# LoRA products of an attention and feed-forward layer placed in halves of the TensorE array

## The chip, the cores and the metric

The kernel runs on the 8 cores of one Trainium2 chip. Every core computes 1024 of the 8192 rows of the output, with no exchange between cores. The metric is the device time of the slowest core, in microseconds (us).

## The reference

One layer on x of shape (4, 2048, 4096), in float32:

```
h   = x + attention(layernorm(x))            # 32 query heads, 8 KV heads, head_dim 128
y   = layernorm(h)
out = h + y @ kernel + bias
        + (y @ A_eff.T) @ B_eff.T            # LoRA, rank 32, one adapter per 1024 rows
        + (y @ A_shared.T) @ B_shared.T      # shared LoRA, rank 32
A_eff = einsum('bn,nri->bri', gate, lora_A);  B_eff = einsum('bn,nor->bor', gate, lora_B)
```

`kernel` is 4096 x 4096. The two adapters of rank 32 stand side by side in the kernel as one of rank 64: `A_cat` (4096 x 64) and `B_cat` (64 x 4096).

## The kernel before, in words

Each core has its own instruction stream per engine, written out by hand; engines wait for one another on counting semaphores, and each engine takes its instructions in the written order. The earlier stages are layer norm and transposes, the projections K, Q, V with the attention interleaved, then the output projection (`wo_mm`, L824) with the second layer norm. At their end the normalized rows stand feature-major in `xn2[0]` and `xn2[1]`, one for each chunk of 512 rows.

The last stage is the feed-forward product. The output of a core is cut into 8 column blocks of 512 (`nb`) and 8 row tiles of 128 (`t`; tiles 0 to 3 are chunk 0, 4 to 7 chunk 1). Tile t accumulates in PSUM bank `cbank[t]` (psP0, psP1, psT, psO and the four banks of psS). One (nb, t) is 32 matmuls of 128x512 in four quarters (`ker_quarter`, L851), each on one buffer `kerb` of weights, which GpSimd's queue loads with a cast from float32 (L962, nine buffers, each reused after tile 7 has read it: `t_kq`), and then one LoRA matmul with 64 contracted rows (`lora_mm`, L857) that closes the accumulation and counts up `t_c`.

For nb = 0 the order on TensorE is: four quarters for tiles 0 to 3, then the A products `Ax = A_cat.T @ xn2[c]` (L873: 32 matmuls for chunk 0, then 32 for chunk 1, each with 64 columns of weights and output on 64 partitions of psS), then a wait for `Ax_bf` and for `B_cat`, `lora_mm` of tiles 0 to 3, and tiles 4 to 7 each with its own `lora_mm`. ScalarE copies each chunk's Ax to bf16 in `Ax_bf` (L490). For nb of 1 to 7, every tile in turn: wait until VectorE has emptied its bank (`v_out`), four quarters, one `lora_mm`.

VectorE adds bias to the residual tile `res` (L658), then the bank (L666), and counts up `v_out`; SyncE stores the tile (L309); ScalarE's queue loads the next residual tile (L480), eight buffers in turn. `B_cat` is loaded by two transfers: rows 0 to 31 by SyncE's queue from a bf16 scratch (L300), rows 32 to 63 by GpSimd's queue from float32, right behind weight block 3 (L966). Both queues have other transfers behind them: the store of the last row tile of h and the bias, and weight blocks 4 to 8.

Of the kernel before, what the change touches and what calls it, by code (L numbers as in the profile page):

```python
# [8 lines left out]
BF16 = mybir.dt.bfloat16  # L9
AF = mybir.ActivationFunctionType  # L10
# [3 lines left out]
D = 4096  # L14
NH = 8
NKC = 32
TOWN = 1024
CH = 512
# [10 lines left out]
OTHER_HEADS = [("K", 0), ("K", 1), ("Q", 0), ("V", 0), ("V", 1), ("Q", 1)]  # L29

LAG = 5


def head_groups(h):
# [52 lines left out]
def build_nc():  # L87
# [14 lines left out]
    lbst = nc.dram_tensor("lbst", [32, D], F32, kind="ExternalInput").ap()  # L102
    out = nc.dram_tensor("out", [TOWN, D], F32, kind="ExternalOutput").ap()

    s_xnew = nc.dram_tensor("s_xnew", [TOWN, D], F32, kind="Internal").ap()
    s_tmpb = nc.dram_tensor("s_tmpb", [32, D], BF16, kind="Internal").ap()
    ident = nc.inline_tensor(np.eye(128, dtype=ml_dtypes.bfloat16), name="ident").ap()

    def sb(name, shape, dt, off_kib):
        return nc.alloc_sbuf_tensor_at(name, shape, dt, offset=SBUF_BASE + int(off_kib * KiB)).ap()  # L110
# [26 lines left out]
    stats = sb("stats", [128, 128], F32, 200.5)  # L137
    asm = sb("asm", [128, 8], F32, 201.25)
    vf = [sb("vf0", [128, CH], BF16, 201.5), sb("vf1", [128, CH], BF16, 202.5)]
    Ax_bf = sb("Ax_bf", [64, TOWN], BF16, 201.5)  # L140

    wos = [sb(f"wos{i}", [128, D], BF16, off) for i, off in enumerate((168, 176, 184, 50, 136, 128, 144, 160))]
    xr = [sb(f"xr{i}", [128, D], F32, off) for i, off in enumerate((64, 80, 64, 80, 96, 32, 96, 32))]
    x2tm = sb("x2tm", [128, D], BF16, 152)
    kerb = [sb(f"kerb{i}", [128, D], BF16, off) for i, off in enumerate((192, 168, 176, 184, 50, 136, 128, 144, 160))]
    B_cat = sb("B_cat", [64, D], BF16, 100)
    bias_sb = sb("bias_sb", [128, D], F32, 32)
    res = [sb(f"res{i}", [128, 512], F32, 112 + 2 * i) for i in range(8)]

    psP = [nc.alloc_psum_tensor("psP0", [128, 512], F32).ap(), nc.alloc_psum_tensor("psP1", [128, 512], F32).ap()]  # L150
    psS = nc.alloc_psum_tensor("psS", [128, 2048], F32).ap()
# [5 lines left out]
    cbank = [psP[0], psP[1], psT, psO] + [psS[:, i * 512:(i + 1) * 512] for i in range(4)]  # L157
# [3 lines left out]
    A3 = A_cat.rearrange("p (kc r) -> p kc r", r=64)  # L161

    def x_buf(t):
        return t % 4 if t < 8 else t % 2
# [29 lines left out]
    with contextlib.ExitStack() as stx:  # L194
        sem = lambda nm: stx.enter_context(nc.semaphore(nm))
# [9 lines left out]
        d_xr = [sem(f"d_xr{i}") for i in range(8)]  # L205
        d_xnew = [sem(f"d_xnew{i}") for i in range(8)]
        d_ker = [sem(f"d_ker{i}") for i in range(9)]
        d_bcat = [sem("d_bcat0"), sem("d_bcat1")]
        d_bias = sem("d_bias")
        d_res = [sem(f"d_res{i}") for i in range(8)]  # L210
        d_out = [sem(f"d_out{i}") for i in range(8)]
# [8 lines left out]
        t_ax = sem("t_ax")  # L220
# [10 lines left out]
        a_ax = sem("a_ax")  # L231
# [11 lines left out]
        v_out = sem("v_out")  # L243

        def sync_prog(e):
            e.dma_start(out=idn[:, :], in_=ident).then_inc(d_idn, 16)
            e.dma_start(out=gate_b[:, :], in_=gate_bi).then_inc(d_gate, 16)

            for t in range(16):
                src = x_oth if t < 8 else x_own  # L250
                if t >= 4:
                    e.wait_ge(a_norm, t - 3 if t < 10 else t - 1)
                if t in (4, 5):
                    e.wait_ge(d_ring[t - 4], 16)
                if t == 6:
                    e.wait_ge(d_x[1], 32)
                if t == 8:
                    e.wait_ge(d_x[3], 32)
                e.dma_start(out=xb[x_buf(t)][:, :], in_=src[(t % 8) * 128:(t % 8 + 1) * 128, :]).then_inc(d_x[x_buf(t)], 16)

            e.wait_ge(t_grp, 32)
            for k in range(33):
                if k >= 2:
                    e.wait_ge(v_lora, k - 1)
                src = lat[k] if k < 16 else lbt[k - 16] if k < 32 else last
                e.dma_start(out=lraw[k % 2][:, :], in_=src).then_inc(d_lraw[k % 2], 16)
            e.wait_ge(v_lout, 2)
            e.dma_start(out=s_tmpb.rearrange("r (a c) -> (r a) c", a=4), in_=lout[:, :]).then_inc(d_tmp, 16)

            def load_xr(qt):  # L270
                e.dma_start(out=xr[qt][:, :], in_=x_own[qt * 128:(qt + 1) * 128, :]).then_inc(d_xr[qt], 16)

            def store_xnew(qt):
                e.wait_ge(v_wo, 8 * qt + 8)
                e.dma_start(out=s_xnew[qt * 128:(qt + 1) * 128, :], in_=xr[qt][:, :]).then_inc(d_xnew[qt], 16)

            e.wait_ge(t_grp, own_group(7, "V", 0) + 1)
            load_xr(0)
            load_xr(1)
            for qt in (0, 1):  # L280
                store_xnew(qt)
                e.wait_ge(a_norm, 17 + qt)
                e.wait_ge(d_xnew[qt], 16)
                load_xr(qt + 2)
            e.wait_ge(t_pt, 128)
            e.wait_ge(t_o, 32)
            load_xr(4)
            load_xr(5)
            store_xnew(2)
            store_xnew(3)  # L290
            for qt in (4, 5):
                store_xnew(qt)
                e.wait_ge(a_norm, 17 + qt)
                e.wait_ge(d_xnew[qt], 16)
                load_xr(qt + 2)
            store_xnew(6)
            e.wait_ge(a_norm, 23)
            e.wait_ge(d_xnew[6], 16)
            e.wait_ge(d_tmp, 16)
            e.dma_start(out=B_cat[0:32, :], in_=s_tmpb).then_inc(d_bcat[0], 16)  # L300
            store_xnew(7)
            e.wait_ge(a_norm, 24)
            e.wait_ge(d_xnew[7], 16)
            e.dma_start(out=bias_sb[:, :], in_=bias_b).then_inc(d_bias, 16)

            for idx in range(64):
                nb, t = divmod(idx, 8)
                e.wait_ge(v_out, idx + 1)
                e.dma_start(out=out[t * 128:(t + 1) * 128, nb * 512:(nb + 1) * 512],  # L309
                            in_=res[idx % 8][:, :]).then_inc(d_out[idx % 8], 16)  # L310
            for i in range(8):
                e.wait_ge(d_out[i], 128)

        def scalar_prog(e):
# [100 lines left out]
            for g in range(64):  # L415
                h, r = divmod(g, 8)
                n = g - LAG
                if g == 0:
# [52 lines left out]
            norm2(7)  # L471

            def load_res(idx):
                nb, t = divmod(idx, 8)
                if idx >= 8:
                    e.wait_ge(d_out[idx % 8], 16 * (idx // 8))
                else:
                    e.wait_ge(t_wo, 64)
                    e.wait_ge(d_xnew[t], 16)
                e.dma_start(out=res[idx % 8][:, :],  # L480
                            in_=s_xnew[t * 128:(t + 1) * 128, nb * 512:(nb + 1) * 512]).then_inc(d_res[idx % 8], 16)
# [5 lines left out]
                load_res(idx)  # L487
            for c in range(2):
                e.wait_ge(t_ax, c + 1)
                e.activation(Ax_bf[:, c * CH:(c + 1) * CH], psS[0:64, c * 512:(c + 1) * 512], AF.Copy).then_inc(a_ax, 1)  # L490
            for idx in range(8, 64):
                load_res(idx)

        def vector_prog(e):
# [95 lines left out]
            for g in range(64):  # L590
                n = g - LAG
                if n >= 0:
# [68 lines left out]
            for idx in range(64):  # L661
                if idx + 1 < 64:
                    add_bias(idx + 1)
                e.wait_ge(t_c, idx + 1)
                e.wait_ge(v_bias, idx + 1)
                e.tensor_add(res[idx % 8][:, :], res[idx % 8][:, :], cbank[idx % 8]).then_inc(v_out, 1)  # L666

        def tensor_prog(e):
            def ln_t(t, src):
# [122 lines left out]
            for g in range(64):  # L792
                h, r = divmod(g, 8)
                n = g - LAG
                proj_own(h, 3 * r)
# [58 lines left out]
                    op.then_inc(t_kq, 1)  # L854

            def lora_mm(nb, t):
                e.matmul(cbank[t], Ax_bf[:, t * 128:(t + 1) * 128], B_cat[:, nb * 512:(nb + 1) * 512],  # L857
                         start=False, stop=True).then_inc(t_c, 1)

            e.wait_ge(a_lt, 48)  # L860
# [7 lines left out]
                    ln_t(23, x2tm)  # L868
            e.wait_ge(v_lout, 3)
            e.wait_ge(a_lt, 64)  # L870
            for c in range(2):
                for kc in range(NKC):
                    op = e.matmul(psS[0:64, c * 512:(c + 1) * 512], A3[:, kc, :],  # L873
                                  xn2[c][:, kc * CH:(kc + 1) * CH], start=(kc == 0), stop=(kc == NKC - 1))
                op.then_inc(t_ax, 1)
            e.wait_ge(a_ax, 1)
            e.wait_ge(d_bcat[0], 16)
            e.wait_ge(d_bcat[1], 16)
            for t in range(4):
                lora_mm(0, t)  # L880
            e.wait_ge(a_ax, 2)
# [2 lines left out]
                    ker_quarter(0, t, q)  # L884
                lora_mm(0, t)
            for idx in range(8, 64):
                nb, t = divmod(idx, 8)
                e.wait_ge(v_out, idx - 7)
                for q in range(4):
                    ker_quarter(nb, t, q)  # L890
                lora_mm(nb, t)

        def gpsimd_prog(e):
            def load_slice(n, src):
# [60 lines left out]
            for j in range(32):  # L955
                if j == 0:
                    e.wait_ge(t_o, 32)
                elif j < 9:
                    e.wait_ge(t_wo, 56 + j)
                else:  # L960
                    e.wait_ge(t_kq, j - 8)
                e.dma_start(out=kerb[j % 9][:, :], in_=ker[j // 4, j % 4]).then_inc(d_ker[j % 9], 16)  # L962
                if j == 3:
                    e.wait_ge(a_norm, 23)
                    e.wait_ge(d_xnew[6], 16)
                    e.dma_start(out=B_cat[32:64, :], in_=lbst).then_inc(d_bcat[1], 16)  # L966

        with nc.Block() as block:
            @block.sync
# [75 lines left out]
```

## Time and profile before

| what | value |
|---|---|
| median of 3 runs | 1447.13 us (1447.06 to 1519.32) |
| profiled execution, its own time | 1448.93 us |
| its span on the slowest core (core 0) | 1447.4 us |
| spans of the 8 cores | 1439.5 to 1447.4 us |
| TensorE busy | 1369.5 us, 95% |
| VectorE, ScalarE, GpSimd busy | 606.5, 369.4, 91.5 us |
| granted TensorE clock, mean by core | 0.987 to 0.994 |

A span runs from a core's first to its last instruction; the execution's own time is the span and 1.5 us around it. Busy shares are averages over stages. The ends of matmul records are modelled: the records of neighbours in a stream overlap, so the distance from start to start is what one costs, and not its duration.

### The profile page before, as it was taken

What the parts mean: (1) busy time and instruction counts of PE and PEld (TensorE: products, weight loads), DVE (VectorE), ACT (ScalarE), POOL (GpSimd) and SP (SyncE); (2) the same over time, 40 slices, a digit from 0 to 9 for tenths busy, and PEclk for the clock granted to TensorE, in tenths of its full rate; (3) what the DMA queues carried; (4) which work ended last, traced back from release to release, by engine and by line L of the source; (5) the groups of instructions that cost most, each with busy time, mean ns of one, the idle gap of its engine ahead of it and who ended that gap; (6) DMA issues with size and microseconds to landing.
All of it is one profiled execution on the core that took longest, in us unless ns stands there. A gap on an engine that the chain in (4) does not pass through costs nothing.

```text
span 1447.4 us, 20476 instructions; the slowest of 8 cores (1439.5 to 1447.4 us)
## 1 busy us (share of the span) xinstructions
PE 1369.5 (95%) x7788; PEld 699.9 (48%) x7936; DVE 606.5 (42%) x867; ACT 369.4 (26%) x385; POOL 91.5 (6%) x141
## 2 busy tenths in 40 slices
PE   1669999998999999999999999999999999999999
PEld 1444554454555555555555555454444444444443
DVE  5561350021677776665555696731211111111111
ACT  3462431143333333333333346450000000000000
POOL 0000000011111110111100000010000000000000
PEclk9989999999999999999999999999999999999999
DMA  8989875499999998989984448799968477495410
GB/s 245 231 223 186 169 172 85 70 162 138 150 179 190 180 175 159 178 137 153 138 125 83 113 175 250 285 227 209 206 177 171 108 172 134 124 186 107 127 57 37
DMA packets 48142, 231.28 MB, mean 160 GB/s; under 512 B 5616, under 2 KB 5616, under 8 KB 34544
## 3 DMA queue, kind: packets, MB, share of 16 engines
q0 software_dynamic: 19632, 109.32, 50.6%
q1 hardware_dynamic: 19200, 103.86, 21.7%
q10 hardware_dynamic: 9216, 16.78, 4.4%
q8 instruction: 67, 1.10, 0.3%
q14 instruction: 27, 0.22, 0.0%
HBM read 305.44 MB, written 33.82 MB: 234 GB/s over the span
## 4 chain that ended last, share of the span: by engine, by line
PE 85%; DMA 9%; DVE 3%; issue 2%; ACT 1%; SPq 0%; DVEq 0%; POOL 0%; ACTq 0%; POOLq 0%
PE psP L689 36%; PE psS L851 15%; PE psP L851 7%; PE psP L824 4%; PE psT L765 4%; PE psS L752 4%; PE psO L777 4%; PE psT L851 3%; PE psO L851 3%; DMA xb<-x_oth 3%; DMA kerb<-ker 2%; PE psS L683 2%; DMA xr<-x_own 1%; DMA ring<-wv 1%; DVE stats L514 1%
## 5 line engine op out<-in xcount | busy, mean ns | idle before, releaser
L689 PE MATMUL psP<-xc,ring 128*128 128x512 bf16 x2472 | 574.1, 380 | 8.1 <-ACT xc L331 3.4
L689 PEld LDWEIGHTS psP<-xc,ring 128*128 128x128 bf16 x2560 | 245.0, 98 | 273.7 <-issue 4.9
L851 PE MATMUL psS<-kerb,xn2c 128*128 128x512 bf16 x1002 | 225.1, 379 | 1.2 <-issue 0.2
L556 DVE TENSOR_REDUCE asm<-psS 128x1 f32<-128x2048 f32 x64 | 146.5, 2289 | 90.3 <-PE psS L752 90.1
L412 ACT ACTIVATE P<-psS,asm 128x2048 bf16<-128x2048 f32 x64 | 125.9, 1968 | 169.8 <-DVE asm L556 148.4
L851 PEld LDWEIGHTS psS<-kerb,xn2c 128*128 128x128 bf16 x1024 | 97.6, 98 | 120.8 <-issue 7.5
L562 DVE COPY PT<-psT 128x1024 bf16<-128x1024 bf16 x128 | 88.4, 691 | 87.9 <-PE psT L765 87.9
L824 PE MATMUL psP<-wos,O_fm 128*128 128x512 bf16 x498 | 113.2, 379 | 2.4 <-DVE xr L610 1.7
L851 PE MATMUL psP<-kerb,xn2c 128*128 128x512 bf16 x501 | 112.8, 379 | 2.1 <-DMA kerb<-ker 1.5
L666 DVE TENSOR_TENSOR res<-res,psS 128x512 f32<-128x512 f32 x32 | 22.0, 688 | 171.8 <-PE psS L857 171.8
L683 PE MATMUL psS<-idn,xtm 128*128 128x128 bf16 x512 | 40.9, 253 | 53.7 <-ACT xtm L321 53.5
L514 DVE BATCH_NORM_STATS2 stats<-xb 128x6 f32<-128x512 f32 x128 | 77.4, 678 | 33.7 <-DMA xb<-x_oth 23.8
L765 PEld LDWEIGHTS psT<-idn,P 128*128 128x128 bf16 x1024 | 67.2, 98 | 32.5 <-issue 5.8
L765 PE MATMUL psT<-idn,P 128*128 128x128 bf16 x1024 | 78.0, 219 | 3.1 <-DVE PT L562 3.1
L851 PEld LDWEIGHTS psP<-kerb,xn2c 128*128 128x128 bf16 x512 | 48.8, 98 | 61.5 <-issue 5.1
L824 PEld LDWEIGHTS psP<-wos,O_fm 128*128 128x128 bf16 x512 | 49.2, 98 | 58.3 <-issue 3.3
L658 DVE TENSOR_TENSOR res<-res,bias_sb 128x512 f32<-128x512 f32 x64 | 43.8, 685 | 56.1 <-DMA bias_sb<-bias_b 37.1
L683 PEld LDWEIGHTS psS<-idn,xtm 128*128 128x128 bf16 x512 | 38.4, 116 | 56.8 <-issue 55.9
L321 ACT ACTIVATE xtm<-xb,stats 128x4096 bf16<-128x4096 f32 x16 | 60.8, 3800 | 12.1 <-DVE stats L507 9.5
L916 POOL DMA_DIRECT2D ring<-wq x48 | 42.7, 898 | 272.6 <-DMA ring<-wq 270.6
L851 PE MATMUL psT<-kerb,xn2c 128*128 128x512 bf16 x250 | 56.8, 379 | 0.3
L851 PE MATMUL psO<-kerb,xn2c 128*128 128x512 bf16 x251 | 56.7, 379 | 0.4 <-issue 0.2
(81 smaller groups left out, 868.5 us busy)
## 6 DMA issues: line engine op xcount, KB each, us to landing
ring<-wq POOLq DMA_DIRECT2D x64, 512.0 KB, 9.4
kerb<-ker POOLq DMA_DIRECT2D x32, 1024.0 KB, 24.3
xb<-x_oth SPq DMA_DIRECT2D x8, 2048.0 KB, 15.3
ring<-wk POOLq DMA_DIRECT2D x16, 1024.0 KB, 12.1
ring<-wv POOLq DMA_DIRECT2D x16, 1024.0 KB, 15.1
xb<-x_own SPq DMA_DIRECT2D x8, 2048.0 KB, 13.1
xr<-x_own SPq DMA_DIRECT2D x8, 2048.0 KB, 10.1
s_xnew<-xr SPq DMA_DIRECT2D x8, 2048.0 KB, 9.9
```

The lines of the kernel that those rows point to most:

```text
L321: e.activation(dst, src, AF.Identity, scale=st(t, 4), bias=st(t, 5)).then_inc(a_norm, 1)
L412: e.activation(P[n % 2][:, :], psS[:, :], AF.Exp, bias=nmx[n % 2], accum_out=sexp[n % 2]).then_inc(a_exp, 1)
L514: op = e.bn_stats(st(t, 16 + 6 * k, 6), xb[x_buf(t)][:, k * 512:(k + 1) * 512])
L556: e.tensor_reduce(nmx[n % 2], psS[:, :], AX.X, ALU.max, negate=True).then_inc(v_max, 1)
L562: e.tensor_copy(PT3[:, half * 8:(half + 1) * 8, (m % 2) * 128:(m % 2 + 1) * 128], psT3).then_inc(v_pt, 1)
L683: op = e.transpose(psL[:, g * 1024 + k * 128:g * 1024 + (k + 1) * 128], src[:, kc * 128:(kc + 1) * 128], idn[:, :])
L689: op = e.matmul(psP[gid % 2], w[:, kc * 128:(kc + 1) * 128], x[:, kc * CH:(kc + 1) * CH], start=(kc == 0), stop=(kc == NKC - 1))
L752: op = e.matmul(psS[:, c * 512:(c + 1) * 512], q, kk[:, (c % 2) * CH:(c % 2 + 1) * CH], start=True, stop=True)
L765: op = e.transpose(psTb[:, k * 128:(k + 1) * 128], P[m % 2][:, blk * 128:(blk + 1) * 128], idn[:, :])
L777: op = e.matmul(psO[:, 0:256], v[:, (blk % 8) * 128:(blk % 8 + 1) * 128], PT3[:, blk, :], start=(blk == 0), stop=(blk == 15))
L824: op = e.matmul(psP[w % 2], O_fm[:, hh * TOWN + qt * 128:hh * TOWN + (qt + 1) * 128], wos[cb][:, hh * 512:(hh + 1) * 512], start=(hh == 0) ...
L851: op = e.matmul(cbank[t], xt[:, kc * CH + (t % 4) * 128:kc * CH + (t % 4 + 1) * 128], kerb[j % 9][:, k * 512:(k + 1) * 512], start=(kc == ...
```

## The change

The A products of the two chunks alternate: for every block of 128 features one matmul of chunk 0 into partitions 0 to 63 of its bank and one of chunk 1 into partitions 64 to 127 of another bank (a column half of the array each). `Ax_bf` becomes 128 x 512, chunk 0 on partitions 0 to 63 and chunk 1 on 64 to 127. `B_cat` stands twice, on partitions 0 to 63 and on 64 to 127, so there are two more transfers, one behind each of the old ones on the same queues. A `lora_mm` of tiles 0 to 3 uses rows 0 to 63 of the array, one of tiles 4 to 7 rows 64 to 127. For nb of 1 to 7 the tiles go in the order 0, 4, 1, 5, 2, 6, 3, 7, and the two `lora_mm` of a pair are issued together behind the second tile's quarters; nb = 0 keeps its order. Waits, stores and residual loads follow the new order (`c_item`, `c_index`).

```diff
--- before.py
+++ after.py
@@ -29,6 +29,21 @@
 OTHER_HEADS = [("K", 0), ("K", 1), ("Q", 0), ("V", 0), ("V", 1), ("Q", 1)]
 
 LAG = 5
+
+
+
+TILES_FIRST = [0, 1, 2, 3, 4, 5, 6, 7]
+TILES = [0, 4, 1, 5, 2, 6, 3, 7]
+
+
+def c_item(idx):
+
+    nb, i = divmod(idx, 8)
+    return nb, (TILES if nb else TILES_FIRST)[i]
+
+
+def c_index(nb, t):
+    return 8 * nb + (TILES if nb else TILES_FIRST).index(t)
 
 
 def head_groups(h):
@@ -137,13 +152,13 @@
     stats = sb("stats", [128, 128], F32, 200.5)
     asm = sb("asm", [128, 8], F32, 201.25)
     vf = [sb("vf0", [128, CH], BF16, 201.5), sb("vf1", [128, CH], BF16, 202.5)]
-    Ax_bf = sb("Ax_bf", [64, TOWN], BF16, 201.5)
+    Ax_bf = sb("Ax_bf", [128, CH], BF16, 201.5)
 
     wos = [sb(f"wos{i}", [128, D], BF16, off) for i, off in enumerate((168, 176, 184, 50, 136, 128, 144, 160))]
     xr = [sb(f"xr{i}", [128, D], F32, off) for i, off in enumerate((64, 80, 64, 80, 96, 32, 96, 32))]
     x2tm = sb("x2tm", [128, D], BF16, 152)
     kerb = [sb(f"kerb{i}", [128, D], BF16, off) for i, off in enumerate((192, 168, 176, 184, 50, 136, 128, 144, 160))]
-    B_cat = sb("B_cat", [64, D], BF16, 100)
+    B_cat = sb("B_cat", [128, D], BF16, 100)
     bias_sb = sb("bias_sb", [128, D], F32, 32)
     res = [sb(f"res{i}", [128, 512], F32, 112 + 2 * i) for i in range(8)]
 
@@ -205,7 +220,7 @@
         d_xr = [sem(f"d_xr{i}") for i in range(8)]
         d_xnew = [sem(f"d_xnew{i}") for i in range(8)]
         d_ker = [sem(f"d_ker{i}") for i in range(9)]
-        d_bcat = [sem("d_bcat0"), sem("d_bcat1")]
+        d_bcat = [sem(f"d_bcat{i}") for i in range(4)]
         d_bias = sem("d_bias")
         d_res = [sem(f"d_res{i}") for i in range(8)]
         d_out = [sem(f"d_out{i}") for i in range(8)]
@@ -298,13 +313,14 @@
             e.wait_ge(d_xnew[6], 16)
             e.wait_ge(d_tmp, 16)
             e.dma_start(out=B_cat[0:32, :], in_=s_tmpb).then_inc(d_bcat[0], 16)
+            e.dma_start(out=B_cat[64:96, :], in_=s_tmpb).then_inc(d_bcat[2], 16)
             store_xnew(7)
             e.wait_ge(a_norm, 24)
             e.wait_ge(d_xnew[7], 16)
             e.dma_start(out=bias_sb[:, :], in_=bias_b).then_inc(d_bias, 16)
 
             for idx in range(64):
-                nb, t = divmod(idx, 8)
+                nb, t = c_item(idx)
                 e.wait_ge(v_out, idx + 1)
                 e.dma_start(out=out[t * 128:(t + 1) * 128, nb * 512:(nb + 1) * 512],
                             in_=res[idx % 8][:, :]).then_inc(d_out[idx % 8], 16)
@@ -471,7 +487,7 @@
             norm2(7)
 
             def load_res(idx):
-                nb, t = divmod(idx, 8)
+                nb, t = c_item(idx)
                 if idx >= 8:
                     e.wait_ge(d_out[idx % 8], 16 * (idx // 8))
                 else:
@@ -487,7 +503,7 @@
                 load_res(idx)
             for c in range(2):
                 e.wait_ge(t_ax, c + 1)
-                e.activation(Ax_bf[:, c * CH:(c + 1) * CH], psS[0:64, c * 512:(c + 1) * 512], AF.Copy).then_inc(a_ax, 1)
+                e.activation(Ax_bf[64 * c:64 * c + 64, :], psS[64 * c:64 * c + 64, c * 512:(c + 1) * 512], AF.Copy).then_inc(a_ax, 1)
             for idx in range(8, 64):
                 load_res(idx)
 
@@ -663,7 +679,7 @@
                     add_bias(idx + 1)
                 e.wait_ge(t_c, idx + 1)
                 e.wait_ge(v_bias, idx + 1)
-                e.tensor_add(res[idx % 8][:, :], res[idx % 8][:, :], cbank[idx % 8]).then_inc(v_out, 1)
+                e.tensor_add(res[idx % 8][:, :], res[idx % 8][:, :], cbank[c_item(idx)[1]]).then_inc(v_out, 1)
 
         def tensor_prog(e):
             def ln_t(t, src):
@@ -854,7 +870,8 @@
                     op.then_inc(t_kq, 1)
 
             def lora_mm(nb, t):
-                e.matmul(cbank[t], Ax_bf[:, t * 128:(t + 1) * 128], B_cat[:, nb * 512:(nb + 1) * 512],
+                rows = slice(64 * (t // 4), 64 * (t // 4) + 64)
+                e.matmul(cbank[t], Ax_bf[rows, (t % 4) * 128:(t % 4 + 1) * 128], B_cat[rows, nb * 512:(nb + 1) * 512],
                          start=False, stop=True).then_inc(t_c, 1)
 
             e.wait_ge(a_lt, 48)
@@ -868,14 +885,15 @@
                     ln_t(23, x2tm)
             e.wait_ge(v_lout, 3)
             e.wait_ge(a_lt, 64)
-            for c in range(2):
-                for kc in range(NKC):
-                    op = e.matmul(psS[0:64, c * 512:(c + 1) * 512], A3[:, kc, :],
+            for kc in range(NKC):
+                for c in range(2):
+                    op = e.matmul(psS[64 * c:64 * c + 64, c * 512:(c + 1) * 512], A3[:, kc, :],
                                   xn2[c][:, kc * CH:(kc + 1) * CH], start=(kc == 0), stop=(kc == NKC - 1))
-                op.then_inc(t_ax, 1)
+                    if kc == NKC - 1:
+                        op.then_inc(t_ax, 1)
             e.wait_ge(a_ax, 1)
-            e.wait_ge(d_bcat[0], 16)
-            e.wait_ge(d_bcat[1], 16)
+            for i in range(4):
+                e.wait_ge(d_bcat[i], 16)
             for t in range(4):
                 lora_mm(0, t)
             e.wait_ge(a_ax, 2)
@@ -884,11 +902,13 @@
                     ker_quarter(0, t, q)
                 lora_mm(0, t)
             for idx in range(8, 64):
-                nb, t = divmod(idx, 8)
-                e.wait_ge(v_out, idx - 7)
+                nb, t = c_item(idx)
+                e.wait_ge(v_out, c_index(nb - 1, t) + 1)
                 for q in range(4):
                     ker_quarter(nb, t, q)
-                lora_mm(nb, t)
+                if t >= 4:
+                    lora_mm(nb, t - 4)
+                    lora_mm(nb, t)
 
         def gpsimd_prog(e):
             def load_slice(n, src):
@@ -964,6 +984,7 @@
                     e.wait_ge(a_norm, 23)
                     e.wait_ge(d_xnew[6], 16)
                     e.dma_start(out=B_cat[32:64, :], in_=lbst).then_inc(d_bcat[1], 16)
+                    e.dma_start(out=B_cat[96:128, :], in_=lbst).then_inc(d_bcat[3], 16)
 
         with nc.Block() as block:
             @block.sync
```

## Rows read from the trace of the kernel before

**Rows 1.** The page: busy time, and the chain that ended last by engine and line.
```profile
PE 1369.5 (95%) x7788; PEld 699.9 (48%) x7936; DVE 606.5 (42%) x867; ACT 369.4 (26%) x385; POOL 91.5 (6%) x141
...
PE 85%; DMA 9%; DVE 3%; issue 2%; ACT 1%; SPq 0%; DVEq 0%; POOL 0%; ACTq 0%; POOLq 0%
```
**Rows 2.** Windows: length, busy (x count) by engine, clock, DMA share, GB/s.
```profile
948.00:982.00 34.00, 32.64 (x197) 16.61 (x198) 9.10 (x16) 13.27 (x11) 3.71 (x7) 1.00 0.98 190
989.30:1003.20 13.90, 13.90 (x65) 6.93 (x64) 1.29 (x2) 0.59 (x1) 0.00 (x0) 1.00 0.98 205
1062.00:1443.00 381.00, 379.01 (x1682) 163.25 (x1715) 66.46 (x103) 0.00 (x0) 10.07 (x19) 1.00 0.56 126
```
**Rows 3.** Chain of waits, around the A products: start, length, what.
```profile
942.69 3.45 PE psP L824 x16
...
948.41 33.73 DMA kerb<-ker
...
989.34 13.93 PE psS L873 x64
1003.27 0.54 PE psP L857 x2
1003.81 0.22 PE psT L857
1004.02 0.22 PE psO L857
1004.24 0.19 issue
1004.42 6.85 PE psS L851 x31
```
**Rows 4.** Chain of waits, one tile of the last stage.
```profile
1018.61 0.32 PE psS L857
1018.93 7.01 PE psS L851 x32
1025.94 0.32 PE psS L857
```
**Rows 5.** Line L873, the A products: duration min/median/max, starts, forms.
```profile
L873 PEld LDWEIGHTS psS<-xn2c,A_cat x64: 106/110/110, 989.3 to 1002.7; 128*64 128x64 bf16 x64
L873 PE MATMUL psS<-xn2c,A_cat x64: 379/379/403, 989.3 to 1002.9; 128*64 128x512 bf16 x64
```
**Rows 6.** Timeline, ScalarE's two copies of Ax.
```profile
996.46 0.59 ACT L490 ACTIVATE Ax_bf<-psS 64x512 bf16<-64x512 f32 x1 [20.05 <-PE psS L873]
1003.37 0.59 ACT L490 ACTIVATE Ax_bf<-psS 64x512 bf16<-64x512 f32 x1 [6.32 <-PE psS L873]
```
**Rows 7.** Timeline, TensorE (PE and its weight loads) around one LoRA matmul.
```profile
1018.23 0.38 PE L851 MATMUL psS<-kerb,xn2c 128*128 128x512 bf16 x1
1018.54 0.39 PE L857 MATMUL psS<-B_cat,Ax_bf 64*128 64x512 bf16 x1
1018.86 0.39 PE L851 MATMUL psS<-kerb,xn2c 128*128 128x512 bf16 x1
...
1018.54 0.09 PEld L857 LDWEIGHTS psS<-B_cat,Ax_bf 64*128 64x128 bf16 x1 [0.42 <-issue]
```
**Rows 8.** Timeline, issue of block 3, B_cat, blocks 7, 8 (GpSimd), B_cat (SyncE).
```profile
948.41 0.53 POOL L962 DMA_DIRECT2D kerb<-ker  x1 [1.20 <-PE psP L824]
951.96 0.51 POOL L966 DMA_DIRECT2D B_cat<-lbst  x1 [3.02 <-DMA s_xnew<-xr]
...
955.32 0.53 POOL L962 DMA_DIRECT2D kerb<-ker  x1 [1.20 <-PE psP L824]
957.04 0.53 POOL L962 DMA_DIRECT2D kerb<-ker  x1 [1.20 <-PE psP L824]
...
951.53 0.33 SPq L300 DMA_DIRECT2D B_cat<-s_tmpb  x1
```
**Rows 9.** DMA issues of blocks 3, 7 and 8 and of B_cat: us to landing last.
```profile
kerb<-ker POOLq DMA_DIRECT2D x1, 1024.0 KB, 33.7
kerb<-ker POOLq DMA_DIRECT2D x1, 1024.0 KB, 65.4
kerb<-ker POOLq DMA_DIRECT2D x1, 1024.0 KB, 70.5
B_cat<-lbst POOLq DMA_DIRECT2D x1, 256.0 KB, 33.1
B_cat<-s_tmpb SPq DMA_DIRECT2D x1, 256.0 KB, 7.9
```
**Rows 10.** Waits from 940 us on: in total, times, longest.
```profile
PE psP L851 <- DMA kerb<-ker: 1.5, 1, 1.5
```
**Rows 11.** Chain of waits, its last piece on core 0.
```profile
1444.34 0.69 DVE res L666
```

## The prediction

> **What bounds the kernel now.** I read the page first: TensorE is busy for 95% of the span and holds 85% of the chain that ended last; transfers hold 9% [rows 1]. Then the windows of the last stage, where all of the change lies: from 1062 to 1443 us TensorE is busy 379.01 of 381.00 us at granted clock 1.00, the 2.4 GHz level, with the DMA engines at 0.56 [rows 2]. So from there on what TensorE no longer does is taken off the end. Around the A products the DMA share is 0.98, and the chain goes through weight block 3 (issued 948.41, landed 982.14, where TensorE stood 1.5 us) before it returns to TensorE [rows 2, 3, 10]. There a new transfer can cost something. VectorE (42%), ScalarE and GpSimd have slack [rows 1].
>
> **Units.** A plain stream of 128x512 matmuls runs at 3.45 / 16 = 0.216 us each [rows 3]. One tile of the last stage takes 7.01 + 0.32 = 7.33 us [rows 4]; its 32 plain matmuls make 6.90, so the LoRA matmul costs 0.43 us, twice its stream time. The timeline shows why: 0.31 us from the last plain start to the LoRA start, 0.32 us from there to the next plain one, and the weight load starts together with its matmul where elsewhere it runs ahead [rows 7]. Each change between the full array and a row half thus costs 0.10 us.
>
> **Part 1, A products.** Before: 64 matmuls in 13.93 us, 0.218 each [rows 3, 5]. After: 32 pairs. If the two column halves run beside one another, a pair costs what one did, 6.97 us. No row shows two at once, so I bound the pair from both sides: 0.218 (fully beside) and 0.436 (one after the other). The weight load, 0.110 us for 64 columns [rows 5], is already hidden at 0.218, and two of them make 0.22: I take 0.22 per pair, 7.0 us, since the halves share neither weights nor bank.
> What was hidden behind it: chunk 0's copy on ScalarE (0.59 us, at 996.46) ran beside chunk 1's products; only chunk 1's copy (1003.37 to 1003.96) was seen, as 0.19 us of waiting before tile 4 at 1004.42 [rows 3, 6]. Now both sums end together. The products begin at 989.34 and end at 996.3; the copies run 996.4 to 997.0 and 997.0 to 997.6 (ScalarE is idle: 20.05 us before the first now [rows 6]). The chain row's end of the products is followed by ScalarE 0.10 us later, and tile 4's matmul starts 0.46 us after the copy, a change of shape included; without it I take 0.3, so the first LoRA matmul starts at 997.3, the four take three steps of 0.216, and tile 4 starts 0.32 later, at 998.3; by then the second copy is 0.7 us old. Against 1004.42: **6.1 us gained**, 0.9 less than the products alone save. If the pair took 0.436, this part would lose 0.9.
>
> **Part 2, pairs of B products.** In nb 1 to 7 there are 28 pairs. Two single ones cost 2 x 0.43 = 0.86. A pair changes shape once, 0.43, and the second adds d. Bounds for d: 0 (it starts with the first) and 0.216 (it follows it in the stream, as the four at 1003.27 to 1004.24 do in the same row half [rows 3]). Nearest is the weight load, 0.09 us [rows 7], which nothing hides here: the second's load comes behind the first's. I take d = 0.09: 28 x (0.43 - 0.09) = **9.5 us gained** (12.0 at d = 0, 6.0 at d = 0.216: even without any overlap half of the changes of shape go). The eight of nb = 0 keep their order and cost.
>
> **Part 3, the two new transfers.** On SyncE's queue 256 KB more go out behind the one issued at 951.53; such a one took 7.9 us to land [rows 8, 9]. Engines are at 0.98 there and move 190 GB/s [rows 2], so the bytes are worth 256 KB / 190 GB/s = 1.3 us of everybody's time, and block 3, on which TensorE stands, lands between 0 and 1.3 us later. I take 1.0: **1.0 us lost**. Its issue, 0.33 us, is ahead of the store of the last rows of h, which waits for VectorE anyway. On GpSimd's queue the new one stands behind block 3 and the old B_cat transfer, ahead of blocks 4 to 8. Block 3 landed at 982.1, the old one at 951.96 + 33.1 = 985.1 [rows 8, 9]: the queue serves in order, and the piece took 3.0 us. The new one lands at about 988 to 989.5; the first LoRA matmul wants it at 997.3: hidden by 8 us. Blocks 4 to 8 land up to 4.3 us later. Block 7 (955.32 + 65.4 = 1020.7, so 1025) is wanted by the fourth quarter of nb = 1, at about 998.3 + 4 x 7.33 + 3 x 1.7 = 1033; block 8 (1027.5, so 1032) for nb = 2, at about 1086 [rows 8, 9]. Hidden; without that cover it would cost the 4.3.
>
> **Part 4, order and end.** A bank of nb is free when VectorE has emptied it; the tile that waits comes at least 4 places later, over 29 us, and an addition takes 0.69 [rows 11], so the held-back count of a pair's first tile delays nobody on TensorE. Only the last pair shows: both banks close together, and VectorE adds them one after the other. The chain ends with one addition [rows 11]; now two, plus a second store beside the first: **0.8 us lost**.
>
> **Sum.** 6.1 + 9.5 - 1.0 - 0.8 = 13.8 us, 1.0%. The profiled execution's 1448.93 becomes 1435.1; it lies 1.8 above the median, so the median 1447.1 becomes **1433.3**.
>
> **A rule against the change.** In the rows the weight load of the next A product, same rows of the array and same columns, runs ahead of the product in flight: 0.218 per product with loads of 0.110 [rows 5]. The Trainium skill (TensorE: Matmul & The Clock Gate, section "Part 3: Packing small matmuls — row/col tiling") says that a weight load overlaps a matmul in flight only where their row groups differ; two column halves have the same rows. By that the A pairs would gain nothing, while the B pairs, of different rows, would. The trace speaks against the strict form, since the loads overlapped in equal row groups; no row shows it for two column halves.
>
> **Rivals.**
> - *B pairs do not overlap, A pairs do.* d = 0.216: 6.1 + 6.0 - 1.0 - 0.8 = 10.3, **1436.8**. For it: the four LoRA matmuls in one half follow at 0.216 [rows 3]. Against: those share one half. 10%.
> - *A pairs do not overlap, B pairs do.* -0.9 + 9.5 - 1.0 - 0.8 = 6.8, **1440.3**. For it: both halves stream from the same 128 rows. 7%.
> - *The change does not do what it says*: neither overlaps. -0.9 + 6.0 - 1.0 - 0.8 = 3.3, **1443.8**. 6%.
> - *Slower: the weight load of one column half waits for the other half's product.* A product then costs its load and the product's full record, 0.110 + 0.379 = 0.489 us [rows 5]; 64 make 31.3 instead of 13.93, 17.4 lost against the rival before: 6.8 - 17.4 = -10.6, **1457.7**. It decides from (13.93 + 6.8) / 64 = 0.324 us per product on. Against it: today's loads run ahead of products in flight. 3%. The skill's rule named above is its harsher reading.
> - *B_cat lands late.* If GpSimd's queue shared its time among blocks 4 to 8, the new transfer could land as late as block 8, 1027.5 [rows 9]; TensorE would stand up to 30 us: **1463**. It is slower than before from a landing at 997.3 + 13.8 = 1011 on. Against it: landings in order. 4%.
>
> **The numbers.** The forecast, both overlapping, has 70%: from 6.1 + 12.0 - 0.7 = 17.4 gained (1429.7) to 10.3 (1436.8). To that comes what executions differ by: the profiled one lay 1.8 above the median. The range 1428.5 to 1442.5 takes in the two rivals with one kind of overlap and leaves out 13% of cases above and a few per cent below. With 2% as what a measurement tells from no change, faster needs under 1418.2 (it would take twice what these products cost at all): 1%. Slower needs over 1476.1, beyond both slow rivals: 2%. Within: 97%.
>
> **What would show it.** In the profile after: 32 pairs of A products in about 7 us (14 says no overlap, over 20 the slow rival); starts of the two LoRA matmuls of a pair 0.0 to 0.1 us apart and a pair of tiles in 14.66 - 0.34 = 14.3 us (14.45 says d = 0.216); tile 4 of nb = 0 starting 9.0 us after the first A product (15.1 now), with a stand of 1 us for ScalarE's first copy in it; a stand of 2 to 3 us before the quarter of block 3; no stand at B_cat; two additions at the end. The forecast fails if a pair of any kind takes longer than two single ones, or if a later weight block becomes a wait.

## The result, and the profile after

The changed kernel takes 1431.98 us in the median of four runs; three of them lie between 1431.84 and 1432.11. Against the kernel before the ratio is 0.9895, 95% interval [0.9866, 0.9924]: 1.05% faster, 15.2 us of 1447.1. Forecast was 1433.3. (Some runs of both kernels fell into a slower state, in which the cores of one die or of both have a lower granted clock; all ratios leave them out.)

| profiled execution | before | after |
|---|---|---|
| own time | 1448.93 us | 1431.84 us |
| span of the slowest core | 1447.4 us (core 0) | 1430.2 us (core 3) |
| first A product, slowest core | 989.3 us | 988.8 us |
| from there to the end of that core's span | 458.1 us | 441.4 us |

The third and fourth rows say where the time came from: in this pair of executions all but 0.6 us of it lies behind the first A product. On all eight cores that stretch is 458.0 to 458.2 us before and 441.3 to 441.4 after, while its start differs from core to core by 8 us. So I read every kernel below by this stretch, which tells tenths of a microsecond apart where whole times don't. The stretch gained 16.7 us and whole times 15.2, so over the runs some 1.5 us were lost ahead of it.

The page of the changed kernel, busy time and the chain that ended last by engine (compare [rows 1]):

```profile
PE 1362.0 (95%) x7936; PEld 697.4 (49%) x7936; DVE 604.2 (42%) x867; ACT 369.5 (26%) x385; POOL 92.0 (6%) x142
...
PE 90%; DMA 4%; DVE 3%; ACT 1%; issue 1%; DVEq 0%; SPq 0%; ACTq 0%; POOLq 0%
```

TensorE holds still more of the chain. Its chain of waits around the A products on core 3 (start, length, what; L890 is what L873 was, L867 was L851, L874 was L857, L506 was L490) answers to [rows 3]:

```profile
988.76 7.07 PE psS L890 x64
...
995.88 0.04 ACT Ax_bf L506
995.92 0.57 issue
996.49 0.60 ACT Ax_bf L506
997.09 0.04 issue
997.13 0.59 PE psP L874 x2
997.72 0.22 PE psT L874
997.94 0.22 PE psO L874
998.15 7.01 PE psS L867 x32
```

The 64 A products take 7.07 us where they took 13.93, 0.221 a pair. The copies of Ax are now on the chain, which they weren't before. Tile 4 starts 9.39 us behind the first A product (15.08 on core 0 before).

One pair of tiles of nb = 1, the same view (compare [rows 4]):

```profile
1027.48 7.01 PE psP L867 x32
1034.49 6.91 PE psS L867 x32
1041.40 0.32 PE psP L874
1041.72 0.00 PE psS L874
```

and its LoRA products in TensorE's timeline (start, length, operation), beside the plain matmul ahead of them (compare [rows 7]):

```profile
1041.02 0.38 PE L867 MATMUL psS<-kerb,xn2c 128*128 128x512 bf16 x1
1041.33 0.39 PE L874 MATMUL psP<-B_cat,Ax_bf 64*128 64x512 bf16 x1
1041.34 0.39 PE L874 MATMUL psS<-B_cat,Ax_bf 64*128 64x512 bf16 x1
...
1041.33 0.09 PEld L874 LDWEIGHTS psP<-B_cat,Ax_bf 64*128 64x128 bf16 x1 [0.42 <-issue]
1041.33 0.09 PEld L874 LDWEIGHTS psS<-B_cat,Ax_bf 64*128 64x128 bf16 x1
```

The second product of the pair starts 0.01 us behind the first and adds 0.00 to the chain; the weight loads of both (PEld) start at the same time. A pair of tiles takes 7.01 + 6.91 + 0.32 = 14.24 us instead of 14.66. The only wait of a TensorE matmul for another engine or a transfer behind 900 us:

```profile
PE psP L874 <- ACT Ax_bf L506: 1.3, 1, 1.3
```

There is none for VectorE, for B_cat or for a weight block on this core. On four others TensorE stands 0.6 to 1.0 us for weight block 3. The stretch adds up: 28 x 0.42 = 11.8 from the pairs, 5.7 from the A part, 0.7 lost to the second addition at the end, 16.8 against 16.7 measured.

### The profile page after: what moved, and what is told of

The parts are those of the page before. It is cut to its first block, busy times and chain, and to the rows that moved or that the text cites. A ratio compares the mean times of both kernels' runs of the same rounds, so it can differ in the third digit from the quotient of the medians.

```text
span 1430.2 us, 20628 instructions; the slowest of 8 cores (1421.8 to 1430.2 us)
## 1 busy us (share of the span) xinstructions
PE 1362.0 (95%) x7936; PEld 697.4 (49%) x7936; DVE 604.2 (42%) x867; ACT 369.5 (26%) x385; POOL 92.0 (6%) x142
## 4 chain that ended last, share of the span: by engine, by line
PE 90%; DMA 4%; DVE 3%; ACT 1%; issue 1%; DVEq 0%; SPq 0%; ACTq 0%; POOLq 0%
PE psP L705 37%; PE psS L867 15%; PE psP L867 8%; PE psP L840 7%; PE psT L781 4%; PE psT L867 4%; PE psO L867 4%; PE psS L768 4%; PE psO L793 4%; DMA xb<-x_oth 3%; PE psS L699 2%; DVE stats L530 1%; ACT xtm L337 1%; DMA ring<-wk 1%; PE psS L890 0%
## 5 line engine op out<-in xcount | busy, mean ns | idle before, releaser
L705 PE MATMUL psP<-xc,ring 128*128 128x512 bf16 x2560 | 588.6, 381 | 2.8 <-ACT xc L347 2.8
L867 PE MATMUL psS<-kerb,xn2c 128*128 128x512 bf16 x1024 | 226.3, 379 | 0.0
L867 PEld LDWEIGHTS psS<-kerb,xn2c 128*128 128x128 bf16 x1024 | 99.9, 98 | 121.0 <-issue 1.1
L867 PE MATMUL psP<-kerb,xn2c 128*128 128x512 bf16 x512 | 113.6, 379 | 0.0
L867 PEld LDWEIGHTS psP<-kerb,xn2c 128*128 128x128 bf16 x512 | 48.8, 98 | 59.9 <-issue 3.2
L682 DVE TENSOR_TENSOR res<-res,psP 128x512 f32<-128x512 f32 x16 | 11.0, 686 | 141.0 <-PE psS L874 141.0
L867 PE MATMUL psT<-kerb,xn2c 128*128 128x512 bf16 x256 | 57.1, 380 | 0.0
L867 PE MATMUL psO<-kerb,xn2c 128*128 128x512 bf16 x256 | 57.1, 379 | 0.0
```

Source lines behind the costliest of these rows:

```text
L705: op = e.matmul(psP[gid % 2], w[:, kc * 128:(kc + 1) * 128], x[:, kc * CH:(kc + 1) * CH], start=(kc == 0), stop=(kc == NKC - 1))
L867: op = e.matmul(cbank[t], xt[:, kc * CH + (t % 4) * 128:kc * CH + (t % 4 + 1) * 128], kerb[j % 9][:, k * 512:(k + 1) * 512], start=(kc == ...
```

## The experiments

The theory: two products in different halves of the array run at the same time, each change between the full array and halves costs 0.10 us, and the rest is what the waits around them take or give. The rivals: the B pairs save only changes of shape; alternating banks or the order of the tiles is enough; the new transfers cost time.

| kernel | first A product to end, by core | ratio to before [95%] |
|---|---|---|
| before | 458.0 to 458.2 | 1 |
| changed | 441.3 to 441.4 | 0.9895 [0.9866, 0.9924] |
| e1 A pairs only | 452.5 to 452.7 | 0.9971 [0.9958, 0.9984] |
| e2 B pairs only | 446.1 to 446.2 | none |
| e3 same half | 453.7 to 453.8 | 0.9978 [0.9968, 0.9988] |
| e4 full rows with zeros | 440.0 to 440.2 | 0.9880 [0.9864, 0.9896] |
| e5 loads threefold | 441.4 to 441.6 | 0.9901 [0.9880, 0.9922] |
| e6 first block in another order | 439.0 to 439.1 | 0.9880 [0.9862, 0.9897] |
| e7 groups of four | 435.6 to 435.8 | 0.9852 [0.9836, 0.9867] |
| e8 as e7, loads later | 435.6 to 435.7 | 0.9844 [0.9818, 0.9869] |
| e9 changed, again | 441.3 to 442.1 | 0.9893 [0.9859, 0.9926] |

The second column is each core's span less the start of the A products in its chain of waits, in the one profiled execution of each kernel. In e9 six cores have 441.3 to 441.5; on the other two the time behind the last matmul is 0.7 us longer.

### One part alone: e1 and e2

e1, against the changed kernel:

```diff
-TILES = [0, 4, 1, 5, 2, 6, 3, 7]
+TILES = [0, 1, 2, 3, 4, 5, 6, 7]
...
-                if t >= 4:
-                    lora_mm(nb, t - 4)
-                    lora_mm(nb, t)
+                lora_mm(nb, t)
```

> The changed kernel with the A products in column halves, but the tiles in their old order and each LoRA product behind its own tile. Both theories are read from the first A product to the end of the core's span: 458.1 us before, 441.5 after. Theory (two products in different halves run at the same time): the 64 A products take 7.07 us as in the changed kernel, tile 4 starts 9.4 us behind the first of them, every later tile takes 7.33, so about 452.5 us from the first A product to the end, and about 1441.5 us in all. Rival (the gain is mostly the B pairs' fewer changes of shape, and the A part gives back in its waits what it saves): over 455 us and over 1444.

The stretch is 452.5 to 452.7 us, 5.5 less than before, and the ratio 0.9971 is 4.2 us. The theory's numbers stand (452.5 us for the stretch). The A part gives 5.5 us and not the 6.9 that its products save.

e2, against the changed kernel:

```diff
-            for kc in range(NKC):
-                for c in range(2):
+            for c in range(2):
+                for kc in range(NKC):
```

> The changed kernel with the A products one chunk after the other again (each chunk still in its column half), the B products in pairs. Theory: A products 13.93 us, tile 4 some 15 us behind the first of them; the two LoRA products of a pair start 0.01 us apart and a pair of tiles takes 14.24 us; one addition more at the end (0.7): about 447 us from the first A product to the end, about 1436 us. Rival (order and pairing save only a change of shape): the second LoRA product 0.216 behind the first, 14.45 us for a pair of tiles, about 453 us and 1442.

No ratio of whole times came of it; the profiled execution took 1438.64 us. Its stretch is 446.15 us, 12.0 less than before. Expected was 447. The pairs are as foreseen; the rest is the A products, whose chain on core 3 shows 13.10 us and not 13.93:

```profile
990.85 13.10 PE psS L890 x64
```

The timeline where chunk 0 ends and chunk 1 begins says why. The first two rows are neighbouring windows of 0.2 us in the middle, with as many matmuls as overlap the window; in a single stream of one half there are three, as in the third row, from a window 0.6 us later:

```profile
996.85 0.84 PE L890 MATMUL psS<-xn2c,A_cat 128*64 128x512 bf16 x6
...
997.07 0.84 PE L890 MATMUL psS<-xn2c,A_cat 128*64 128x512 bf16 x6
...
997.74 0.81 PE L890 MATMUL psS<-xn2c,A_cat 128*64 128x512 bf16 x3
```

Six at once is two streams, so the first products of chunk 1 run beside the last ones of chunk 0, although they stand behind them in the program. 13.93 - 13.10 = 0.83 us is four products.

### Is it the halves: e3

```diff
-                    op = e.matmul(psS[64 * c:64 * c + 64, c * 512:(c + 1) * 512], A3[:, kc, :],
+                    op = e.matmul(psS[0:64, c * 512:(c + 1) * 512], A3[:, kc, :],
...
-                rows = slice(64 * (t // 4), 64 * (t // 4) + 64)
-                e.matmul(cbank[t], Ax_bf[rows, (t % 4) * 128:(t % 4 + 1) * 128], B_cat[rows, nb * 512:(nb + 1) * 512],
+                rows = slice(0, 64)
+                e.matmul(cbank[t], Ax_bf[rows, t * 128:(t + 1) * 128], B_cat[rows, nb * 512:(nb + 1) * 512],
```

`Ax_bf` and ScalarE's copies go back to 64 partitions with it.

> The changed kernel with its order, but all A products in columns 0 to 63 (alternating banks) and all LoRA products in rows 0 to 63. Theory (the overlap comes from the halves): A products 0.218 us each, 13.93; both copies of Ax seen behind them; the second LoRA product of a pair 0.216 behind the first, 14.45 us for a pair of tiles; about 454.3 us from the first A product to the end, some 1443.5 us. Rival (alternating banks is enough for products to run beside one another, or the gain is the order of the tiles): 441.5 us and 1432.

Chain of waits of core 4, the A products and a pair of nb = 1:

```profile
990.38 13.73 PE psS L890 x63
...
1042.71 6.91 PE psS L867 x32
1049.62 0.32 PE psP L874
1049.93 0.22 PE psS L874
```

(The chain has 63 of the 64 A products, as the copy of chunk 0 waits for the 63rd.) With the same order and the same banks, but one half, a product costs 0.218 again and the second LoRA product 0.22 instead of 0.00. The rival that banks or order are enough falls. What is left of the gain, 458.1 - 453.7 = 4.4 us, is what fewer changes of shape give (28 x 0.21 = 5.9) less the copies now seen and the second addition.

### Is the 0.43 us the change of shape: e4

The LoRA products use all 128 rows; the 64 rows of Ax that belong to the other chunk are zero.

```diff
-    Ax_bf = sb("Ax_bf", [128, CH], BF16, 201.5)
+    Ax_bf = sb("Ax_bf", [128, TOWN], BF16, 201.5)
...
+            e.memset(Ax_bf[64:128, 0:CH], 0.0).then_inc(v_zero, 1)
+            e.memset(Ax_bf[0:64, CH:2 * CH], 0.0).then_inc(v_zero, 1)
...
-                rows = slice(64 * (t // 4), 64 * (t // 4) + 64)
-                e.matmul(cbank[t], Ax_bf[rows, (t % 4) * 128:(t % 4 + 1) * 128], B_cat[rows, nb * 512:(nb + 1) * 512],
+                e.matmul(cbank[t], Ax_bf[:, t * 128:(t + 1) * 128], B_cat[:, nb * 512:(nb + 1) * 512],
```

with the old order and single LoRA products, as in e1.

> A products in column halves; the LoRA products over all 128 rows, the half of Ax that belongs to the other chunk set to zero, old order of tiles, each LoRA product behind its own tile. Theory (0.10 us each way is the change of the array's shape, not the LoRA operands): a tile takes 33 x 0.216 = 7.12 us, so two take 14.24, as a pair does in the changed kernel; nb = 0 gains 4 x 0.21 and the end one addition: about 440 us from the first A product to the end, about 1430.3 us. Rival (the 0.43 us belong to the LoRA product's own operands and wait): 7.33 us a tile, 452.5 us, 1441.5.

Chain of waits of core 5, one tile of nb = 0:

```profile
1004.72 0.22 PE psS L877
1004.93 6.91 PE psS L871 x32
1011.84 0.22 PE psS L877
```

A LoRA product costs 0.22 and the 32 plain ones 6.91; the 0.10 us on each side are gone. So the array's change of shape was half of what a single LoRA product cost. The Trainium skill (TensorEngine Tiling (Array Packing), section "Key Properties") says that changing the tiling mode drains the array; the trace fits that, with 0.10 us each way here. With a product of double height and half of it zeros, two tiles take the same 14.24 us as a pair in halves. The B half of the change could thus be had without pairing, and in whole time the two can't be told apart (0.9880 and 0.9895 of the kernel before, intervals overlapping).

### What the new transfers cost: e5, e8, e9

e5 adds as many bytes again, twice, behind the new transfers on both queues:

```diff
+            for i in range(4):
+                e.dma_start(out=dum[0][32 * i:32 * i + 32, :], in_=s_tmpb[:, 0:2048]).then_inc(d_dum[0], 16)
...
+                    for i in range(4):
+                        e.dma_start(out=dum[1][32 * i:32 * i + 32, :], in_=lbst[:, 0:2048]).then_inc(d_dum[1], 16)
```

> The changed kernel with two more transfers as large as each of its two new ones (the same source, written to free space) right behind them on the same two queues; nobody waits for them before the end. Theory (new transfers are worth their bytes where TensorE stands for block 3 and are hidden behind it): the stand before block 3 grows by up to 2.6 us on the cores that have one, weight blocks 4 to 8 land 6 us later and no stand comes of it; 0 to 3 us slower than the changed kernel in all. Second theory, from the changed kernel's profile, where no stand grew: nothing at all, within 1 us. Rival (blocks 4 to 8 are next to the limit): a stand of over 3 us in nb = 1.

The longest stand for block 3 grew from 1.0 us in the changed kernel (its cores 4 and 5) to 3.4 on core 1; four of eight cores stand 1.9 us or more. Behind it nothing changes: the stretch is 441.5, so later blocks stay hidden. The waits, the chain and the windows of core 1 (window, length, busy by engine, granted clock, DMA share, GB/s):

```profile
PE psP L873 <- DMA kerb<-ker: 3.4, 1, 3.4
...
944.30 35.65 DMA kerb<-ker
979.96 0.14 issue
980.09 6.44 PE psP L873 x16
...
970.00:976.00 6.00, 6.00 (x29) 2.74 (x28) 0.00 (x0) 2.31 (x3) 0.00 (x0) 1.00 1.04 259
976.00:980.00 4.00, 0.69 (x4) 0.10 (x1) 0.00 (x0) 0.00 (x0) 0.00 (x0) 0.88 0.94 261
980.00:983.00 3.00, 2.91 (x7) 1.02 (x8) 0.00 (x0) 0.00 (x0) 0.00 (x0) 0.50 1.03 254
```

The stand costs a second time here: behind it the granted clock is 0.50, the 1.2 GHz level, and the 16 matmuls take 6.44 us instead of 3.61, which they take behind the stand of 1.0 us in the changed kernel. Not every stand does this. On core 1 of e7 (below) TensorE stood 2.6 us for the same block, and the clock stayed at 1.00 (its wait, chain and a window):

```profile
PE psP L867 <- DMA kerb<-ker: 2.6, 1, 2.6
...
978.88 3.61 PE psP L867 x16
...
980.00:982.00 2.00, 2.00 (x11) 0.93 (x10) 0.00 (x0) 0.00 (x0) 0.00 (x0) 1.00 1.10 292
```

In whole time e5 can't be told from the changed kernel: the slowest core's A products begin at 990.0, where the changed kernel has 988.8 and 987.6 in two executions. The stand of 3.4 us is of the size that the theory allows, but e7, without the added transfers, has one of 2.6. So e5 doesn't show that bytes lengthen the stand.

e9, the changed kernel again, is the yardstick:

> The changed kernel once more on this chip, as a yardstick for how far the start of the A products moves between executions: 441.4 us from the first A product to the end on all cores, the first A product of the slowest core between 986 and 991 us, 1430 to 1434 us in all, 0.988 to 0.992 of the kernel before.

It gives the same ratio (0.9893), but its cores stand up to 2.2 us for block 3 where the first execution had 1.0. From one execution to the next that stand moves by more than the 1.0 us that I had priced. Chain of waits of core 5, its slowest:

```profile
944.30 34.47 DMA kerb<-ker
978.77 0.14 issue
978.90 5.22 PE psP L867 x16
...
994.70 0.60 ACT Ax_bf L506
995.30 0.56 issue
995.86 0.59 PE psP L874 x2
```

The quarter behind the stand of 2.2 us takes 5.22 us and not 3.61 (on core 4, behind one of 2.0, it takes 3.61), and the first copy of Ax ends 0.56 us ahead of the first LoRA product.

e8 has the groups of e7 (below) and takes both bf16 transfers away from ahead of block 3:

```diff
-            e.wait_ge(d_tmp, 16)
-            e.dma_start(out=B_cat[0:32, :], in_=s_tmpb).then_inc(d_bcat[0], 16)
-            e.dma_start(out=B_cat[64:96, :], in_=s_tmpb).then_inc(d_bcat[2], 16)
             store_xnew(7)
             e.wait_ge(a_norm, 24)
             e.wait_ge(d_xnew[7], 16)
+            e.wait_ge(d_tmp, 16)
+            e.dma_start(out=B_cat[0:32, :], in_=s_tmpb).then_inc(d_bcat[0], 16)
+            e.dma_start(out=B_cat[64:96, :], in_=s_tmpb).then_inc(d_bcat[2], 16)
```

> The kernel with groups of four, with both bf16 transfers of B_cat on SyncE's queue moved behind the store of the last rows (about 978 us) instead of ahead of it (about 951); they are wanted behind tile 7, at about 1009 us. Theory (transfers ahead of block 3 are worth their bytes to the cores that stand for it: 512 KB at 190 GB/s are 2.7 us at most, and a stand over 2 us also costs the clock): the stand before block 3 is gone or under 1 us on every core, the first A product never later than 989 us, the total 0 to 2 us below that of the groups of four as they were (ratio to the kernel before 0.984 to 0.985). Rival (block 3 is late because of the other weight blocks and x, not because of these): stands as before on some cores, total the same. Second rival: B_cat now lands after 1009 and TensorE stands for it. From the first A product to the end 435.6 us in any but the last case.

Seven cores have no stand for block 3, one has 0.5 us (e7: up to 2.6, on six cores); the first A products begin at 986.9 at the latest (e7: 988.3), and no core waits for B_cat. In whole time 0.9844 against 0.9852 is no difference that the intervals show.

A stand also depends on when the core arrives, so the time from the issue of block 3 to its landing says more. Over the eight cores of one profiled execution of each:

| kernel | B_cat and added transfers on SyncE's queue beside block 3 | block 3, issue to landing: mean (by core) |
|---|---|---|
| before | 256 KB | 33.1 us (31.7 to 34.1) |
| changed | 512 KB | 32.3 us (30.9 to 33.3) |
| e9, changed again | 512 KB | 33.1 us (31.8 to 34.5) |
| e7 | 512 KB | 33.0 us (31.4 to 34.9) |
| e5 | 1024 KB | 32.0 us (27.3 to 35.7) |
| e8 | none | 30.7 us (27.0 to 32.7) |

With both transfers out of its way block 3 lands some 2 us sooner, as the theory has it. From 256 to 1024 KB the mean doesn't rise, so a price by the byte isn't shown; e5 only spreads the cores further apart. What sets the landing stays open.

### What the A part gave back: e6

```diff
-TILES_FIRST = [0, 1, 2, 3, 4, 5, 6, 7]
-TILES = [0, 4, 1, 5, 2, 6, 3, 7]
+TILES_FIRST = [2, 6, 3, 7, 0, 4, 1, 5]
+TILES = [2, 6, 3, 7, 0, 4, 1, 5]
...
-            e.wait_ge(a_ax, 1)
-            for i in range(4):
-                e.wait_ge(d_bcat[i], 16)
-            for t in range(4):
-                lora_mm(0, t)
-            e.wait_ge(a_ax, 2)
-            for t in range(4, 8):
+            for t in (6, 7, 4, 5):
                 for q in range(4):
                     ker_quarter(0, t, q)
+                if t == 6:
+                    e.wait_ge(a_ax, 2)
+                    for i in range(4):
+                        e.wait_ge(d_bcat[i], 16)
+                lora_mm(0, t - 4)
                 lora_mm(0, t)
```

`t_kq` is counted at tile 5, and three residual loads stand ahead of the last evacuations in place of four.

> The changed kernel with the tiles in the order 2, 6, 3, 7, 0, 4, 1, 5 in every column block, and in nb = 0 the LoRA products of tiles 0 to 3 held back and issued with those of 6, 7, 4, 5: tile 6 starts right behind the A products and covers both copies of Ax. Theory (what the A part gave back, 9.39 - 7.07 = 2.3 us, is the wait for the copies and four single LoRA products): tile 6 starts 7.1 to 7.2 us behind the first A product, 439.3 us from there to the end, about 1429.8 us. Rival (VectorE's later start, with residual loads of 14 to 50 us behind a full queue, holds a bank up in nb = 1): a wait of TensorE for VectorE, and 1432 or more.

Chain of waits of core 6:

```profile
987.06 7.03 PE psS L890 x64
994.09 7.01 PE psS L867 x32
1001.10 0.32 PE psT L874
1001.42 0.00 PE psS L874
```

Tile 6 follows the A products at once, both copies are behind it, and no wait for VectorE appears. The stretch is 439.05, 2.3 less than the changed kernel: exactly what stood between the A products and tile 4. The ratio is 0.9880.

### Fewer changes of shape still: e7

```diff
-                lora_mm(0, t - 4)
-                lora_mm(0, t)
+                if t in (7, 5):
+                    for tt in (t - 5, t - 1, t - 4, t):
+                        lora_mm(0, tt)
...
+                elif not last and t in (7, 5):
+                    for tt in (t - 5, t - 1, t - 4, t):
+                        lora_mm(nb, tt)
```

The waits for `Ax_bf` and `B_cat` move from tile 6 to tile 7 with it.

> As the kernel before it, and the LoRA products in groups of four, two of each half alternating, behind every fourth tile; in the last column block one group of four, one pair, two single ones, so that the end has one addition. Theory (a pair adds one stream time, and a change of shape comes once a group): 15 groups save 0.43 - 0.216 each, 3.2 us, and the end 0.4: about 435.7 us from the first A product to the end, about 1426.3 us. Rival (four additions at once on VectorE, or the wait for a bank four tiles later, become TensorE's wait; or the second pair does not overlap): a wait for VectorE in the trace, or over 0.9 us from a group's first LoRA start to the next tile, and no gain over the kernel before it.

Chain of waits of core 3, a group behind tiles 2, 6, 3, 7:

```profile
1051.94 0.32 PE psT L874
1052.26 0.00 PE psS L874
1052.26 0.21 PE psO L874
1052.47 0.00 PE psS L874
```

Four LoRA products cost 0.53 us on the chain, and one start of 0.10 us behind them; four single ones cost 4 x 0.32 and four such starts. The stretch is 435.65, 22.4 less than before, and the ratio 0.9852 [0.9836, 0.9867] is 21 us. Its stretch is some 5.7 us shorter than that of the changed kernel. By whole times the two intervals touch, but e8, with the same groups, took 1423.0 to 1425.7 us in four runs on the chip on which the changed kernel took 1430.2 to 1432.9 (e9).

## Why the prediction was right or wrong

- **The verdict.** What failed is the step "With 2% as what a measurement tells from no change": it put 97% on no change, though the sum under it was 13.8 us, 1.0%. The measurement's own interval is 0.3% to each side, so 1.05% is a gain clear of no change. Faster should have been the forecast in words as it was in the sum; the times shown of before, 1447.06 and 1447.13 with a profiled execution 1.8 us above, had hinted at it. The reason given for the 1%, that a gain to under 1418.2 would take twice what these products cost at all, is miscounted too: at 0.218 and 0.43 us each they cost about 41 us (13.93 and some 27), and the gain would be 28.9.
- **Part 2, the pairs: mis-sized.** "I take d = 0.09", because nothing hides the second weight load, which was put behind the first one. The timeline shows 0.01 and the chain 0.00: both weight loads run at the same time, at 1041.33. The term was 11.8 us, not 9.5; the range had its end at 12.0. e3 shows that the halves make it, e4 that the other half of the cost was the change of shape. The Trainium skill (TensorE: Matmul & The Clock Gate, section "Part 3: Packing small matmuls — row/col tiling") has matmuls of different tiles start about 4 ns apart; the trace agrees as far as its hundredths go.
- **Part 1, the A products: nearly right.** Pairs took 0.221 (forecast 0.22). The rival by the rule on row groups is refuted for column halves: loads of 0.110 us in equal rows were hidden, 7.07 us in all. Tile 4 came 9.39 us behind the first product, not 9.0: the wait between the first copy and the first LoRA product was under-sized, 0.56 us on core 5 of e9 and about 0.64 on core 3 of the changed kernel, where I had taken 0.3. (On core 3 the product starts 0.04 behind the end of the second copy too; but on core 5 of e9 it starts 0.05 ahead of that end, so it is the first copy that releases it.) The term is 5.7 and not 6.1, and e6 got back the 2.3 that the copies and four single products took.
- **Part 3, the transfers: the step failed, the price may be luck.** The step was "block 3, on which TensorE stands, lands between 0 and 1.3 us later", with a stand of 2 to 3 us before it and 1.0 us lost. Block 3 took 33.1 us from issue to landing before, and 32.3 and 33.1 in two executions after. The slowest core had no stand at all, and the longest was 1.0 us (2.2 in e9), where the kernel before had 1.8. Some 1.5 us were still lost ahead of the first A product, as whole times gained 15.2 us and the stretch 16.7; what lost them stays open. That B_cat itself is hidden held in all runs, and blocks 4 to 8 too, even with the loads threefold.
- **Part 4, the end: right.** 0.7 lost (0.8 forecast); no wait for VectorE.
- **The sum** of 13.8 came out 1.4 below the measured 15.2. Of the sum 14.8 belong to the stretch, which gained 16.7. The sum is nearer to its measurement than its main term is (9.5 for 11.8), because 0.4 too much in Part 1 and 0.5 too little lost ahead of the stretch made up for a part of the 2.3: that much of it is luck.

## What to carry to other kernels

Products with half of the rows or columns of the array should be issued next to one another in different halves; each pair then costs what one does, and several pairs in a run share one change of shape. Where 64 rows are contracted, as here, and pairing is awkward, filling up with zeros to the full height costs the same as a pair in halves. When the work in front of a dependent copy is shortened, look for independent matmuls to put between the two, and give short changes a yardstick in a stretch of the trace that is equal on all cores.

## What the runs showed of the hardware that was not expected

- Products in different halves need not run one after the other as they stand in the program: 32 products of one column half followed by 32 of the other overlapped by about four (13.10 us instead of 13.93).
- A stand of 3.4 us at a matmul brought the granted clock from 1.00 to 0.50, and the 16 matmuls behind it took 6.44 us instead of 3.61. A stand of 2.2 us did the like on core 5 of e9 (5.22 us); one of 2.6 us on core 1 of e7 left the clock at 1.00.
- From the first A product on, the eight cores take the same time within 0.2 us in every kernel but e9 (0.8); what differs between cores, up to 12.4 us (978.4 to 990.9 us for the first A product in e2), lies ahead of it.
